# Four places for the context blocks of a key and value stage, in place of two

**Trace summary.** One profiled execution on the slowest core, in us unless ns is written; L12 is line 12 of the kernel. 1 busy time (PEld: TensorE's weight loads), 2 busy tenths in 40 slices (PEclk: granted clock), 3 DMA queues, 4 the chain that ended last, 5 costly groups with the idle time before them and its releaser, 6 DMA issues.

```text
span 289.3 us, 6406 instructions
## 1 busy us (share of the span) xinstructions
PE 250.6 (87%) x2313; PEld 190.0 (66%) x2313; DVE 171.3 (59%) x488; ACT 158.7 (55%) x311; POOL 130.4 (45%) x134
## 2 busy tenths in 40 slices
PE   6697396977799889999999978899778999999984
PEld 3576384756578658899888767668566844555652
DVE  1746868475867888889885225586554638222102
ACT  2055579596979679999999991112001313333211
POOL 2107568494969438778897880370011310000000
PEclk9799889799999999999999999999999999999999
DMA  6833475548571179936080535992000003176601
GB/s 143 202 91 109 130 184 143 154 116 176 139 191 36 37 216 363 382 107 205 18 293 3 183 129 162 386 407 83 0 2 1 0 0 78 71 273 224 223 9 36
DMA packets 35062, 41.28 MB, mean 143 GB/s; under 512 B 2904, under 2 KB 31320, under 8 KB 34904
## 3 DMA queue, kind: packets, MB, share of 16 engines
q1 hardware_dynamic: 34168, 40.26, 45.7%
q10 hardware_dynamic: 868, 0.66, 1.0%
HBM read 38.53 MB, written 0.26 MB: 134 GB/s over the span
## 4 chain that ended last, share of the span: by engine, by line
PE 50%; DVE 16%; ACT 13%; issue 7%; DMA 6%; SPq 3%; POOL 3%; DVEq 0%; ACTq 0%; POOLq 0%
PE banks L1305 8%; PE banks L1312 7%; PE banks L1737 6%; PE banks L1698 5%; ACT S L682 4%; DMA S<-in_ctxT_dram 4%; PE banks L1513 3%; PE banks L1410 3%; PE banks L1487 3%; PE banks L1488 3%; PE banks L1319 3%; ACT R L624 2%; ACT banks L690 2%; DVE S L932 2%; PE banks L1516 2%
## 5 line engine op out<-in xcount | busy, mean ns | idle before, releaser
L523 POOL TENSOR_TENSOR S<-S 128x768 f16<-128x768 f32 (+1 forms) x34 | 54.8, 1614 | 15.0 <-ACT S L686 15.0
L1312 PE MATMUL banks<-S 64*128 64x256 f32 x384 | 47.9, 397 | 7.8 <-DMA S<-in_ctxT_dram 7.4
L932 DVE TENSOR_REDUCE S<-banks 128x2 f32<-128x512 f32 (+1 forms) x68 | 46.0, 684 | 3.1 <-PE banks L1410 1.6
L1312 PEld LDWEIGHTS banks<-S 64*128 64x128 f32 x384 | 37.5, 194 | 15.4 <-DMA S<-in_ctxT_dram 8.0
L682 ACT ACTIVATE S<-banks 128x1024 f16<-128x1024 f32 x34 | 35.3, 1038 | 3.7 <-PE banks L1488 3.2
L1487 PE MATMUL banks<-S,R 66*128 66x256 f16 x136 | 32.0, 272 | 2.4 <-DVE S L1033 1.5
L1488 PE MATMUL banks<-S,R 128*128 128x256 f16 x136 | 32.1, 273 | 0.0
L479 POOL TENSOR_TENSOR S<-S 128x256 f16<-128x256 f32 x32 | 20.8, 671 | 20.5 <-ACT S L608 20.2
L1513 PE MATMUL banks<-R,S 128*128 128x129 f16 x272 | 28.2, 220 | 1.5 <-POOL S L523 1.0
L1305 PE MATMUL banks<-S 128*128 128x256 f32 (+3 forms) x112 | 25.6, 374 | 4.0 <-DVE S L1078 1.8
L686 ACT ACTIVATE S<-banks 128x768 f32<-128x768 f32 (+1 forms) x34 | 27.4, 807 | 0.0
(11 more groups left out here) (217 smaller groups left out, 468.8 us busy)
## 6 DMA issues: line engine op xcount, KB each, us to landing
R<-in_wo_dram SPq DMA_DIRECT2D x11, 1024.0 KB, 5.9
S<-in_ctxT_dram SPq DMA_DIRECT2D x32, 192.0 KB, 3.6
R<-in_wi_dram SPq DMA_DIRECT2D x6, 1024.0 KB, 12.3
wi_res<-in_wi_dram SPq DMA_DIRECT2D x5, 1024.0 KB, 11.0
S<-in_ctx_dram SPq DMA_DIRECT2D x16, 192.0 KB, 2.6
R<-R SPq DMA_DIRECT2D x16, 128.0 KB, 2.5
rowv<-in_rows_dram SPq DMA_DIRECT2D x1, 1280.5 KB, 7.4
S<-in_gates_dram SPq DMA_DIRECT2D x1, 768.0 KB, 7.4
```

Of the source, the lines that this page charges most:

```text
L523: pool.tensor_tensor(p_lo[:, k % PV_RING, 0:n], prob[:, k % PROB_RING, 0:n], p_hi[:, k % PV_RING, 0:n], ALU.subtract).then_inc(sem("plo0_d ...
L932: dve.tensor_reduce(pmax[:, :, bass.ds(i, 1)], v(bank[banks + s], "p (a k) -> p a k", a=2), AX.X, ALU.max).then_inc(sem("max_done"), 1)
L1312: ins = pe.matmul(dst[l], stationary[half, k], moving[half, k], start=k == 0, stop=k == NCK - 1)
```

**Starting point.**

| what | value |
| --- | --- |
| time, median of 3 runs | 292.73 us (291.43 to 294.69) |
| profiled execution | 291.12 us, span 289.3 us |
| mean granted TensorE clock | 0.982 |
| PE busy | 250.6 us (87%) |
| DVE busy | 171.3 us (59%) |
| ACT busy | 158.7 us (55%) |
| POOL busy | 130.4 us (45%) |
| 24 key and value products of a group, line 1312, last group start | 89.8 us |
| load of one turned half block, 192 KB, median issue to landing | 3.6 us |

**Task.**

```python
xn = layernorm(ctx, ln_x_g, ln_x_b)          # 4096 x 192
ln = layernorm(latents, ln_l_g, ln_l_b)      # 256 x 256
q  = ln @ Wq.T
kv = concatenate([xn @ Wkv.T, ln @ Wlkv.T])  # 4352 keys and values
k, v = kv[..., :256], kv[..., 256:]          # 4 heads of 64
qn = rmsnorm(q, qn_g) * SCALE
kn = rmsnorm(k, kn_g)
attn = softmax(where(full_mask, qn @ kn.T, -max))   # needs each query's maximum
out = attn @ v
```

**Patch.** The context blocks get four places in place of two. Two of them lie in the buffer S, one in the room of the late expert weights and one in the room of the resident expert weights. The loops of SyncE, VectorE and TensorE over the middle groups have bodies of four steps and run half as often; those of ScalarE and GpSimd keep two. SyncE loads four groups at the start, and in a step reload comes before copy_high. Head 0's maxima are taken five groups behind. The queries are rounded to 16 bits on ScalarE (after step 2) and their rest is taken on GpSimd (after step 3) in place of VectorE after step 1; they are transposed once, after step 4, and q_max is gone. TensorE's matmuls ahead of the first product are 44 in place of 20, and ScalarE's table of roots is loaded ahead of three of its DMA issues.

```diff
@@ -164,6 +165,7 @@
         def upper(n):
             return level(n + 1)
 
+        third_place = take
         wi_late = v(R[:, HEADS * NKEY:], "p (e k n) -> p e k n", e=E - NRES, k=H2)
 
         def wi_of(e):
@@ -172,8 +174,10 @@
 
         S = sb("S", [P, 13248])
         take, pos = region(S)
-        ctxn = v(take(2 * 2 * DC), "p (s t c) -> p s t c", s=2, t=2)
-        ctxt = v(take(2 * NCK * PAIR), "p (s k n) -> p s k n", s=2, k=NCK)
+        def context_place(room):
+            return v(room(2 * DC), "p (t c) -> p t c", t=2), v(room(NCK * PAIR), "p (k n) -> p k n", k=NCK)
+
+        places = [context_place(take) for _ in range(2)]
         wc = v(take(NCK * C), "p (k n) -> p k n", k=NCK)
         wq = two(take(2 * C))
         wl = two(take(2 * 512))
...
@@ -213,6 +216,8 @@
         gqk = take(DH)
         cmean = take(P)
         bfree = v(take(NCK * P), "p (k n) -> p k n", k=NCK)
+        places += [context_place(third_place), context_place(take)]
+        ctxn, ctxt = [a[0] for a in places], [a[1] for a in places]
 
         take, pos = region(S)
         gw = two(take(2 * 3 * C))
...
@@ -345,22 +351,22 @@
         @block.sync
         def _(sp):
             def load_ctx(g, s):
-                sp.dma_start(ctxn[:, s], cn[bass.ds(g, 1)].rearrange("g p t c -> p (g t) c")
+                sp.dma_start(ctxn[s], cn[bass.ds(g, 1)].rearrange("g p t c -> p (g t) c")
                              ).then_inc(sem(f"ctx_in{s}"), 16)
                 load_turned(g, s)
 
             def load_turned(g, s):
                 for half in lane:
-                    sp.dma_start(ctxt[half, s], cT[bass.ds(g, 1)].rearrange("g p k n -> p (g k) n")
-                                 ).then_inc(sem(f"turned_in{s}"), 16)
+                    sp.dma_start(ctxt[s][half], cT[bass.ds(g, 1)].rearrange("g p k n -> p (g k) n")
+                                 ).then_inc(sem(f"block_in{s}"), 16)
 
             def reload(g, s):
 
                 sp.wait_ge(sem("ctx_stats"), g + 1)
-                sp.dma_start(ctxn[:, s], cn[bass.ds(g + 2, 1)].rearrange("g p t c -> p (g t) c")
+                sp.dma_start(ctxn[s], cn[bass.ds(g + NSLOT, 1)].rearrange("g p t c -> p (g t) c")
                              ).then_inc(sem(f"ctx_in{s}"), 16)
                 sp.wait_ge(sem("kv_mm"), g + 1)
-                load_turned(g + 2, s)
+                load_turned(g + NSLOT, s)
 
             def copy_high(g):
 
@@ -378,11 +384,12 @@
                 sp.dma_start(colc[at + 32:at + CK, 1], cols_ctx[0:32, 1:4]).then_inc(sem("wc_in"), 16)
             load_ctx(0, 0)
             sp.dma_start(wq, v(wqT, "(k p) n -> p k n", k=2)).then_inc(sem("latent_weights_in"), 16)
-            load_ctx(1, 1)
-            for g in range(4):
+            for g in range(1, NSLOT):
+                load_ctx(g, g)
+            for g in range(NSLOT):
+                reload(g, g)
                 if g == 3:
                     copy_high(0)
-                reload(g, g % 2)
                 if g == 1:
 
                     sp.dma_start(keyA[DH:DH + 1], key_ones).then_inc(sem("keyA_in"), 16)
@@ -391,11 +398,11 @@
                         sp.dma_start(keyA[DH + 1:KR, h, :], mask16).then_inc(sem("mrow_in"), 16)
                 if g == 2:
                     sp.dma_start(wl, v(wlkvT, "(k p) n -> p k n", k=2)).then_inc(sem("latent_weights_in"), 16)
-            with sp.Fori(2, NCP // 2 - 1) as it:
-                for s in range(2):
-                    copy_high(2 * it + s - 3)
-                    reload(2 * it + s, s)
-            for g in range(NCP - 5, NCP - 1):
+            with sp.Fori(1, NCP // NSLOT - 1) as it:
+                for s in range(NSLOT):
+                    reload(NSLOT * it + s, s)
+                    copy_high(NSLOT * it + s - 3)
+            for g in range(NCP - NSLOT - 3, NCP - 1):
                 copy_high(g)
             sp.wait_ge(sem("keyB_done"), 16 * NPAIR)
             sp.dma_start(keyA[0:DH, :, NCTX:], keyB[0:DH, :, NCTX:]).then_inc(sem("latent_high"), 16)
...
@@ -446,8 +453,6 @@
             pool.memset(small[:, 140:172], RMS_EPS / RANGE)
             pool.memset(ones[:], 1.0)
             pool.memset(ones16[:], 1.0)
-            pool.memset(q_max[:, :, :, DH:DH + 1], -BIG * VALID)
-            pool.memset(q_max[:, :, :, DH + 1:KR], BIG)
             pool.memset(q_exp[:, :, :, DH + 1:KR], BIG)
             pool.memset(mask16, VALID)
             pool.memset(val16[:, :, :, V1:V1 + 1], 1.0).then_inc(sem("pool_consts"), 1)
@@ -504,6 +509,10 @@
                     scale_keys(1, 1)
                 else:
                     pool_step(g, g % 2)
+                if g == 3:
+                    pool.wait_ge(sem("q_split"), 1)
+                    pool.tensor_tensor(q_exp[:, :, :, 0:DH], v(qn, "p (a h d) -> p a h d", a=H2, h=HEADS),
+                                       q_hh[:, :, :, 0:DH], ALU.subtract).then_inc(sem("q_split"), 1)
             with pool.Fori(0, 4) as it:
                 for k in range(2):
                     pool_step(2 * it + 7 + k, (7 + k) % 2)
...
@@ -563,10 +572,10 @@
             act.dma_start(colc[:, 2], cols_ctx[32:, 1:4].unsqueeze(0).to_broadcast([2, CK, 3])
                           ).then_inc(sem("wc_in"), 16)
             act.dma_start(xbuf[:], v(x[0], "(h p) c -> p h c", p=P)).then_inc(sem("x_in"), 16)
+            nc.scalar.preload_act_table(ACT.Sqrt)
             act.dma_start(cst[:, 0:C_TRI], consts[:, 0:C_TRI]).then_inc(sem("ident_in"), 16)
             act.dma_start(rowv[:, 0:early], rows[0:early].partition_broadcast(P)).then_inc(sem("rows0_in"), 16)
             act.dma_start(mask8, v(mask, "o (p n) -> (o p) n", n=P)).then_inc(sem("mask_in"), 16)
-            nc.scalar.preload_act_table(ACT.Sqrt)
             act.wait_ge(sem("ident_in"), 16)
             act.activation(id16[:], ident, ACT.Copy).then_inc(sem("id16_done"), 1)
 
@@ -656,6 +665,11 @@
                     act.activation(qsq, bank[4], ACT.Square).then_inc(sem("q_sq"), 1)
                     act.wait_ge(sem("q_ss"), 1)
                     act.activation(qsd, qss, ACT.Sqrt, scale=1.0 / DH).then_inc(sem("q_sd"), 1)
+                if g == 2:
+                    act.wait_ge(sem("qn_ready"), 1)
+                    act.activation(v(q_hh, "p a h (c d) -> p (a h) c d", c=2),
+                                   heads8(qn).unsqueeze(2).to_broadcast([P, 2 * HEADS, 2, DH]), ACT.Copy
+                                   ).then_inc(sem("q_split"), 1)
             with act.Fori(0, 4) as it:
                 for k in range(2):
                     act_step(2 * it + 7 + k, (7 + k) % 2)
...
@@ -816,6 +830,8 @@
 
 
 
+            link(dve.memset(qT_max[DH:KR], BIG))
+            dve.memset(qT_max[DH:DH + 1], -BIG * VALID)
             link(dve.memset(cmean, 0.0))
             for half in lane:
                 ins = dve.memset(cmean[half, half], 1.0 / DC)
@@ -859,25 +875,16 @@
                 link(dve.reciprocal(qr, qsd))
                 dve.tensor_tensor(heads8(qf), heads8(bank[4]), per_head(qr), ALU.mult).then_inc(sem("q_scaled"), 1)
 
-            def q_split():
-                dve.wait_ge(sem("qn_ready"), 1)
-                exact = v(qn, "p (a h d) -> p a h d", a=H2, h=HEADS)
-                link(dve.tensor_copy(q_max[:, :, :, 0:DH], exact))
-                for a in range(2):
-                    dve.tensor_copy(v(q_hh[:, a], "p h (c d) -> p h c d", c=2),
-                                    q_max[:, a, :, 0:DH].unsqueeze(2).to_broadcast([P, HEADS, 2, DH]))
-                link(dve.tensor_tensor(q_exp[:, :, :, 0:DH], exact, q_max[:, :, :, 0:DH], ALU.subtract), "q_split")
-
             def q_store():
                 dve.wait_ge(sem("qT_mm"), 1)
-                link(dve.tensor_copy(v(qT_max[0:KR], "p h t -> p (h t)"), bank[6].bitcast(F16)[0:KR, :]))
+                link(dve.tensor_copy(v(qT_max[0:DH], "p h t -> p (h t)"), bank[7].bitcast(F16)[0:DH, :]))
                 link(dve.tensor_copy(v(qT_hh, "p h t -> p (h t)"), bank[7].bitcast(F16)), "qT_ready")
 
 
-            def ctx_stats(g, s):
-                dve.wait_ge(sem(f"ctx_in{s}"), 8 * (g - s) + 16)
+            def ctx_stats(g, s, c):
+                dve.wait_ge(sem(f"ctx_in{c}"), 4 * (g - c) + 16)
                 for t in range(2):
-                    ins = dve.bn_stats(c_st[:, s, t], ctxn[:, s, t])
+                    ins = dve.bn_stats(c_st[:, s, t], ctxn[c][:, t])
                 ins.then_inc(sem("ctx_bn"), 1)
 
             def ctx_aggr(g, s):
...
@@ -932,27 +939,25 @@
                 dve.tensor_reduce(pmax[:, :, bass.ds(i, 1)], v(bank[banks + s], "p (a k) -> p a k", a=2), AX.X, ALU.max
                                   ).then_inc(sem("max_done"), 1)
 
-            def dve_step(g, s):
+            def dve_step(g, s, c):
 
                 def has(p, n):
                     return not isinstance(p, int) or 0 <= p < n
                 if has(g, NCP):
                     raw_keys(g, s)
                 if has(g + 1, NCP):
-                    ctx_stats(g + 1, 1 - s)
```

(75 more changed lines are left out.)

**Outcome.** Run time went down by 4.8%.

The changed kernel takes 277.61 us (median of 4 runs, 276.91 to 278.21); the kernel before took 292.08 us beside it (median of 4, 290.19 to 294.69). The ratio is 0.9524, with a 95% interval of 0.9461 to 0.9587: faster by 4.8%. The profiled execution's span went from 289.3 to 276.0 us, and the mean granted TensorE clock from 0.982 to 0.999.

What follows compares the result with a forecast made beforehand. Late context transfers bounded the groups, with nearly saturated engines the next limit close behind. 292.7 - 5.9 (pace) - 2.5 (query split) - 1.5 (warm-up) + 0.6 (tail) = 283.4 us, range 278 to 288.5 us.

Steps and rivals of the forecast that it cites:

- this wait: Middle groups: TensorE idled 7.4 us before five key products for unlanded turned blocks; four places and loads first should end it.
- query split: On VectorE from 27.94 us, holding group 2's keys until just before the square at 32.07 us; moving it saves about 2.5 us.
- its price in the tail: One more maximum at the end of the context groups costs 0.6 us.
- The pace of a group: Squares of groups 2 to 15: 4.55 us each before, 4.1 us estimated after, 5.9 us saved over 13 groups.
- this margin: Middle groups: 4.1 us estimated against ScalarE's 3.68 us, because engines are that full and coupled both ways.
- The warm-up: Before TensorE's first products: 24 more matmuls fill the idle gap to 9.43 us and raise the clock, saving 1.5 us.
- The danger that they would run late at 0.22 us each: Extra matmuls end at 11.9 us, 2.5 us late; with unchanged group pace, 295.8 us; slower by over 1%: 0.03.

**Why the prediction was right, and which terms were too small.**

**Main cause.** The kernel before lost most of this time to blocks that landed late. It had two places for the context, and its loads stood in SyncE's queue behind waits for old key copies and stored keys. The prediction named this wait, and it was right. With the changed kernel put back to two places and to key copies ahead of loads, and all else kept, it took 285.21 us in place of 277.61 us, and TensorE waited 7.6 us for turned blocks. (The kernel before took 289.78 us beside the one and 291.43 us beside the other, so times compare to within 1 to 2 us.) The traces compare more closely. This is the time from group 0's square to the first score of the attention:

| kernel | us | over the changed one, us |
| --- | --- | --- |
| changed (four places, loads ahead of copies, maxima five groups behind, split on ScalarE and GpSimd) | 72.50 | |
| the same, key copies ahead of loads | 72.50 | 0.00 |
| the same, copies ahead and maxima four groups behind | 73.14 | 0.64 |
| the same, two places, loads ahead | 73.18 | 0.68 |
| the same, query split on VectorE | 77.53 | 5.03 |
| the same, loads ahead and maxima four groups behind | 80.00 | 7.50 |
| the same, two places, copies ahead | 80.69 | 8.19 |
| before | 85.02 | 12.52 |

So the late blocks cost 8.2 us of the 12.5 us and the query split 5.0 us; the two together are 0.7 us more than the whole. Four places are sufficient, also with the old order and the old lag of four groups (278.38 us). So is the new order with two places and the new lag, nearly (279.38 us). The two remedies do not add up, as each ends the same wait. The Trainium skill, DMA: Bandwidth & Descriptors, in its part on where the fixed 2 us goes, says that a semaphore wait happens on the issuing sequencer and not in the DMA engines. The traces agree: before, SyncE waited 14.4 us for stored keys with loads queued behind.

**The lag of the maxima.** The prediction counted only its price in the tail, 0.6 us. It is in truth a condition of the new order. Loads ahead of copies let the copies land later, and with four groups of lag, loads first and four places, TensorE waited 6.7 us for key copies (1.1 us in the changed kernel) and the kernel took 284.63 us. The tail's price was small: between the squares of groups 15 and 16 and the first score the lead over the kernel before fell by about 0.2 us (13.46 to 13.28 us).

**The pace of a group: right in kind, too small.** The prediction took 4.55 us a group before and guessed 4.1 us after, 5.9 us saved over 13 groups. Measured over the same stretch, squares of group 2 to 15, the changed kernel needs 51.03 us, 3.93 us a group: 8.1 us saved. From group 6 on it is 33.68 us for nine groups, 3.74 us each, close to the 3.67 us that the last groups showed before. From group 2 to 6 it is 4.34 us each, no better than before (4.26 us). The prediction had added 0.4 us to ScalarE's pace for engines that hinder each other. That gave 0.24 us too little for each of the first four groups and 0.36 us too much for each of the nine behind them; this margin is the term of the sum that was sized wrong. The trace of before had shown three groups in a row at 3.7 us, with every engine coupled as it is after. The limit now is ScalarE or GpSimd, as the changed kernel's windows show (us, then busy time and number for PE, PEld, DVE, ACT and POOL, PEclk, DMA share, GB/s):

```profile
50.00:60.00 10.00, 9.39 (x90) 7.06 (x88) 8.59 (x31) 10.00 (x25) 9.47 (x11) 1.00 0.76 190
```

ScalarE is busy throughout, but the chain of what ended last runs through GpSimd here, with gaps of up to 0.9 us before its operations that the profile does not explain. No run tells the two apart.

**The clock: left out.** Some waits of TensorE were followed by slower products. These windows of the kernel before show it, in the same columns:

```profile
48.80:50.60 1.80, 0.01 (x1) 0.00 (x0) 1.56 (x7) 1.64 (x5) 1.80 (x3) 1.00 0.87 183
50.60:55.20 4.60, 4.57 (x26) 3.41 (x27) 0.97 (x5) 1.44 (x4) 3.21 (x4) 0.63 0.74 190
55.80:58.80 3.00, 2.94 (x26) 2.24 (x24) 2.73 (x11) 2.86 (x9) 1.17 (x2) 1.00 0.47 131
```

After 1.8 us of idling the granted clock of the next stretch was 0.63, a mean of the two levels of 1.2 and 2.4 GHz, and 24 products took 4.55 us; those of the next group took 2.86 us at full clock. In this trace, of the 8.4 us between groups 6 and 13, 1.7 us are slower products and 6.7 us idle time before products whose block had not landed (1.82, 3.14, 1.54 and 0.20 us). That the kernel's time needs the slower products is not shown. With two places and copies ahead of loads, an execution at a mean granted clock of 1.000 took 286.07 us, and the traced one, at 0.987, 287.1 us. And slower products need not cost time. With two places and loads ahead, and with four places and copies ahead, group 3's products took 4.55 us after 1.92 us of idling, where the changed kernel's took 2.86 us after the same idling; group 3's square stood 14.3 us behind group 0's in all three, as it waited for something else. Nor does a wait always slow the products: those of 3.14 and 1.54 us did not. The Trainium skill, TensorE: Matmul & The Clock Gate, Part 1, says that 1.2 GHz is the idle state and that activity lifts it. The warm-up and the slow products agree with that; which waits bring the clock down, the traces leave open.

**The query split: right in place, too small.** The prediction put 2.5 us on moving the split off VectorE, since group 2's keys stood behind it. The traces show 4.64 us between groups 1 and 2. The split back on VectorE alone cost 5.6 us (283.2 us), 5.0 us of it ahead of the first score; the other 0.6 us is not explained. Two things were missing in the term. VectorE's wait for GpSimd's product, 1.39 us before the split began, goes too. And TensorE idles 4.59 us behind the split, and its products are slower after it: 24 took 4.88 us with the split put back, and 3.08 us in the kernel before, where 2.65 us of matmuls at a granted clock of 0.50 stood between. On ScalarE the rounding takes 1.04 us, and group 3's square stands 5.5 us behind group 2's (3.6 us before), so 1.9 us of the lead is lost there. At group 4 it comes back, as the kernel before then waits for the late products.

**The warm-up: smaller than forecast.** The prediction wanted 24 more matmuls to fill TensorE's gap ahead of the first products and to raise the clock. The 44 matmuls ended at 8.93 us, as forecast (6.87 us for 44, where 20 had taken 4.45 us). The 24 more thus took 2.4 us, 0.10 us each, in place of 0.22 us. The granted clock of the rows reads 1.00 during the warm-up of both kernels, so it is the time of a matmul that shows the rise. The danger that they would run late at 0.22 us each did not come. The first products took 1.57 us for 12 in place of 2.93 us. But TensorE then waited 1.13 us for group 0's block, so only 0.76 us was ahead at group 0. This was not tried alone. The square of group 0 stood between 16.92 and 18.27 us in the runs with 44 matmuls, so 0.76 us can't be told from chance.

**The sum.** In the prediction's terms: pace 8.1 us (5.9 forecast), split 4.6 us (2.5), warm-up 0.8 us (1.5), tail -0.2 us (-0.6): 13.3 us, the difference of the spans, where 9.3 us was forecast. The measured 277.61 us lies just under the lower end of the range, 278 us; the ratio of 0.9524, taken of the 292.7 us from which the prediction started, gives 278.8 us, just inside it. The terms stood on the right mechanisms, and the two main ones were each cut by a precaution or an omission. Three smaller parts were not tried alone: the longer loop bodies, the single transposition of the queries, and ScalarE's earlier load of its table of roots. All were in the kernel that took 285.21 us with two places and copies ahead of loads, so they are not what removed those 8.2 us.

**What to carry to other kernels.**

When a trace shows a stretch in which the engines already run without the wait in question, its pace is the estimate for the stretches of the same kind; a margin for coupling belongs only where a row shows it, here in the first groups, where the queries are made too. A load's delay could be taken away here by more places or by an earlier turn in the queue, and once one was done the other brought 0.7 us at most in the traces. Before putting one kind of transfer ahead of another in a shared queue, look at how soon the one put behind is needed, and lengthen its lag in the same step: left out, that cost 7.0 us here. Slower products behind a wait are a price only where the next step waits for them.

**What was not expected of the hardware.**

TensorE's products were slower behind some waits and not behind others. 24 products took 4.55, 4.17 and 4.88 us after idling of 1.68, 1.40 and 4.59 us, where the same products took 2.86 us otherwise. In the kernel before a wait of 1.82 us did the same, and one of 3.14 us did not. After the same 1.92 us of idling group 3's products took 4.55 us in two of these kernels and 2.86 us in the changed one and the four others. The length of the wait alone does not tell it in these traces; what does stays open.
